# Cross attention's output with tokens on the partitions, a column of ones beside each head's values, and a transpose ahead of the projection

## What was changed

The cross output is summed with tokens on the partitions. The transposed exponentials of a chunk are now the stationary operand, and the moving operand is a table with 9 columns for each head that has keys in the chunk: its 8 value columns and a column of ones. There are 25 pairs of head and chunk, and a chunk moves 18 or 27 columns, so a tile takes 10 matmuls instead of 26. VectorE takes the reciprocal of the 16 row sums of each token and multiplies with a broadcast. Since the projection wants channels on the partitions, each item transposes its output (new group OT; four transposes into one bank) and ScalarE copies it to `oT`. The values of an A item come from ten matmuls into one bank instead of three, and one VectorE instruction masks them. The columns of ones are loaded once at the start by a DMA into both buffers of `v_flat`. `ORDER` and `BANK_TURNS` are new for all engines; the numbers of filler units and of all other units are the same.

```diff
-PAIRS = [(g, c) for g in range(GROUPS) for c in range(g * GK // P, -(-(g + 1) * GK // P))]
...
+CHUNK_HEADS = [(c * P // SK, (min((c + 1) * P, H * SK) - 1) // SK + 1) for c in range(FK)]
+PAIRS = [(h, c) for c, (first, end) in enumerate(CHUNK_HEADS) for h in range(first, end)]
+CHUNK_PAIRS = [(PAIRS.index((first, c)), PAIRS.index((end - 1, c)) + 1) for c, (first, end) in enumerate(CHUNK_HEADS)]
+OW = HD + 1
...
# ORDER["tensor"], first line of each
-        "X1 V1 X1 K2 X2 V1 X1 K1 X1 K1 V1 Z2 X1 K1 V2 X2 V1 K1 V3 X1 V1 X1 V2 K1 X1 V3 K1 V3 X1 V1 K1 X3 K1 V3 X1 K2 X2 "
+        "X1 V1 Z1 X2 Z1 X4 K17 V3 X2 V4 X3 V4 K1 V4 K1 V1 X2 V1 X2 V2 X2 K5 V3 X2 V1 P1 K1 P1 V3 P2 V1 P5 V3 X1 U1 V1 X2 "
...
# TensorE, value_units
-                    for n, (a, b) in enumerate(CHUNKS):
-                        to = opens(it, "VF", n)
-                        for c in range(a, b):
-                            start = c * P % SK
-                            last = mm(to[:, tile(c - a)], keys_in[:, s, start:start + P], wv, start=True, stop=True)
...
+                    to = opens(it, "VF")
+                    for c, (first, end) in enumerate(CHUNK_HEADS):
+                        start, pairs = c * P % SK, CHUNK_PAIRS[c]
+                        last = mm(to[:, pairs[0] * HD:pairs[1] * HD], keys_in[:, s, start:start + P], wv[:, first * HD:end * HD], start=True, stop=True)
...
+                def turn(part):
+                    some = parts(it)[part]
                     for t in some:
                         pe.wait_ge(*ps.drained(it, "O", t))
+                    to = opens(it, "OT", part)
+                    for t in some:
+                        last = tr(to[:, tile(t - some[0])], o_out[:, t], ident)
+                    last.then_inc(ps.fill(it, "OT", part), 1)
...
-                    for part in range(2):
-                        of = flat_ones if part else v_flat[:, s]
-                        for i, grp, c, first, final in OUTPUT_STEPS:
-                            last = mm(to[32 * grp:32 * grp + 32, tile(part)], of[:, i], probsT[:, tile(c)],
-                                      start=first, stop=final, tile_position=(0, 32 * grp), skip_group_check=True)
+                    for c, (first, end) in enumerate(CHUNK_HEADS):
+                        pairs = CHUNK_PAIRS[c]
+                        last = mm(to[:, first * OW:end * OW], probsT[:, tile(c)], v_flat[:, s, pairs[0]:pairs[1]].rearrange("p n w -> p (n w)"),
+                                  start=(c == 0), stop=(c == FK - 1), skip_group_check=True)
...
# ScalarE, value_units
+                def turned(part):
...
+                    act.wait_ge(*ps.full(it, "OT", part))
+                    a(oT[:, cols], ps.bank(it, "OT", part)[:, 0:len(some) * P], ACT.Copy).then_inc(ps.empty(it, "OT", part), 1)
...
# VectorE, value_units
-                    step(v.reciprocal(inv_sum, o[:, P:2 * P]))
-                    v.tensor_tensor(oT[:, tile(t)], o[:, 0:P], inv_sum, ALU.mult).then_inc(ps.empty(it, "O", t), 1)
+                    step(v.reciprocal(inv_sum, o[:, :, HD]))
+                    v.tensor_tensor(o_out[:, t].rearrange("p (h d) -> p h d", d=HD), o[:, :, 0:HD], inv_sum.unsqueeze(2).to_broadcast([P, H, HD]),
+                                    ALU.mult).then_inc(ps.empty(it, "O", t), 1)
```

More of the change, by code:

```diff
@@ L33 @@
 CHUNKS = [(0, 4), (4, 8), (8, FK)]
-PAIRS = [(g, c) for g in range(GROUPS) for c in range(g * GK // P, -(-(g + 1) * GK // P))]
-OUTPUT_STEPS = sorted(((i, g, c, c == g * GK // P, i + 1 == len(PAIRS) or PAIRS[i + 1][0] != g) for i, (g, c) in enumerate(PAIRS)),
-                      key=lambda s: (s[2] - s[1] * GK // P, s[1]))
+CHUNK_HEADS = [(c * P // SK, (min((c + 1) * P, H * SK) - 1) // SK + 1) for c in range(FK)]
+PAIRS = [(h, c) for c, (first, end) in enumerate(CHUNK_HEADS) for h in range(first, end)]
+CHUNK_PAIRS = [(PAIRS.index((first, c)), PAIRS.index((end - 1, c)) + 1) for c, (first, end) in enumerate(CHUNK_HEADS)]
+OW = HD + 1
 RING = 4
@@ L75, in value_groups @@
     if it.stage == "A":
-        yield from ([(("VF", n), 1)] for n in range(len(CHUNKS)))
+        yield [(("VF",), 1)]
     for t in range(TILES):
@@ L79, in value_groups @@
         if t == TILES // 2 and len(parts(it)) > 1:
+            yield [(("OT", 0), 1)]
+        yield [(("O", t), 1)]
+        if t == TILES // 2 and len(parts(it)) > 1:
             yield [(("Y", 0), 1)]
-        yield [(("O", t), 1)]
+    yield [(("OT", len(parts(it)) - 1), 1)]
     yield [(("Y", len(parts(it)) - 1), 1)]
@@ L132 @@
     "sync":
-        "L2 U2 Z1 U1 Z1 U2 L1 U20 L1 U2 L1 U1 Z1 U2 L1 Z1 U2 Z3 W1 Z1",
+        "Z4 L2 U4 L1 U4 L1 U20 L1 U4 L1 Z4 W1",
     "gpsimd":
[3 rows of a table removed]
[3 rows of a table added]
     "tensor":
[16 rows of a table removed]
-    "scalar":
[10 rows of a table removed]
-    "vector":
[11 rows of a table removed]
[10 rows of a table added]
+    "scalar":
[9 rows of a table added]
+    "vector":
[10 rows of a table added]
 }
 BANK_TURNS = (
[L182 to L189, removed]
+    "012345670132546666666666666666667013254670134670251330251146730254167304444442514627533057140573621045104501743777777777"
+    "774533061222745302222222222222222276145302756142735061743724350617243524061470613457061324561340726130752461307520460460"
+    "462062013627504137541376527560246702541370367032657401653270162705162305147645214532017465302741563027431560127402156421"
+    "640327513642013570462135746021357416302541630243243247516053125034726135407261354072641352067413675243167524167520341673"
+    "502450167345207777345731746651736254021574154154154743617025367052367417640156740152360170523674025613742051367134671524"
+    "671504677771751111111110466666632754103627541036275410362703627063275621370452631704523167046527065327413251734250167425"
+    "301642534257016706706711136402751360421650473216054733333333333333333333333333333333332160547773213261035426666666666666"
+    "666666613542013540127653401276543012"
 )
@@ L209, in bank_order @@
             yield from ((int(bank), *group) for bank, *group in next(streams[turn[0]]))
-WIDTHS = {"k_set": (D, 1, GH), "q_set": (D, 1), "v_set": (D, len(PAIRS) * GH * HD), "o_set": (D, 1, D),
+WIDTHS = {"k_set": (D, 1, GH), "q_set": (D, 1), "v_set": (D, len(PAIRS)), "o_set": (D, 1, D),
           "layer_set": (CH * D, 2 * HC * P, HC * D, 2 * HC, 2, D), "rot_set": (4 * TILES * LD, LAYERS * 4 * LD),
@@ L322, in build @@
         wq, bq_col = cut(q_set, WIDTHS["q_set"])
-        wv, flat_ones = cut(v_set, WIDTHS["v_set"])
+        wv, own_key = cut(v_set, WIDTHS["v_set"])
         wo, bv_col, bo_row = cut(o_set, WIDTHS["o_set"])
-        flat_ones = flat_ones.rearrange("p (c h) -> p c h", h=GH * HD)
         wqkv = sb("w_qkv", [P, LAYERS, 3 * INNER])
@@ L348, in build @@
         k_diag = sb("k_diag", [P, 2, GH, SK])
-        v_flat = sb("v_flat", [P, 2, len(PAIRS), GH * HD])
+        v_flat = sb("v_flat", [P, 2, len(PAIRS), OW])
         probs = sb("probs", [P, 2, FK * P])
@@ L353, in build @@
         oT = sb("oT", [P, S])
-        inv_sum = sb("inv_sum", [P, P])
+        inv_sum = sb("inv_sum", [P, H])
+        o_out = sb("o_out", [P, TILES, D])
         hidden = sb("hidden", [P, TILES, F])
@@ L395, in build @@
         root = {k: sb(f"root_{k}", [P, 3, TILES]) for k in "XZF"}
-        minus_half = sb("minus_half", [P, TILES])
+        minus_half = sb("minus_half", [P, 2 * LH])
         ones = oT_l[:, 0, 0:P]
@@ L409, in build @@
         ps = Banks(bank_order(), psum, [sem(f"filled{n}") for n in range(8)], [sem(f"emptied{n}") for n in range(8)])
-        ident_in, k_in, q_in, v_in, o_in = (sem(n) for n in ("ident_in", "k_in", "q_in", "v_in", "o_in"))
+        ident_in, k_in, q_in, v_in, o_in, ones_in = (sem(n) for n in ("ident_in", "k_in", "q_in", "v_in", "o_in", "ones_in"))
         masks_in, rot_in, second_in, shift_in, bias_in, wd_in = (sem(n) for n in ("masks_in", "rot_in", "second_in", "shift_in", "bias_in", "wd_in"))
@@ L490, in load_units @@
                     sp.wait_ge(*ps.full(before2(it), "K"))
-                    sp.wait_ge(*ps.full(before2(it), "VF", len(CHUNKS) - 1))
+                    sp.wait_ge(*ps.full(before2(it), "VF"))
                     sp.dma_start(keys_in[:, n], io["keys"][it.batch]).then_inc(keys_loaded[n].sem, 16)
@@ L517, in _ @@
             sp.dma_start(v_set, io["v_set"]).then_inc(v_in, 16)
+            sp.dma_start(v_flat, io["value_ones"]).then_inc(ones_in, 16)
             sp.dma_start(o_set, io["o_set"]).then_inc(o_in, 16)
@@ L551, in inverse_root @@
                 pool.wait_ge(*spread_ready[name](it, i))
-                g.tensor_tensor(root[name][:, i], spread[name][:, i], minus_half, ALU.pow).then_inc(root_ready[name].sem, 1)
+                g.tensor_tensor(root[name][:, i], spread[name][:, i], minus_half[:, 0:TILES], ALU.pow).then_inc(root_ready[name].sem, 1)
             def feed_root(stream, feed, i):
@@ L672, in value_units @@
                     pe.wait_ge(v_in, 16)
```

(107 more changed lines are left out.)

## What the kernel has to compute

```python
# stage 1: cross attention with projections
qh, kh, vh = split_heads(q @ Wq + bq), split_heads(k @ Wk + bk), split_heads(v @ Wv + bv)
attn = softmax(einsum('bhqd,bhkd->bhqk', qh, kh) / sqrt(8), axis=-1)
out = einsum('bhqk,bhkd->bhqd', attn, vh)          # then heads side by side, (4, 512, 128)
x = x + out @ Wo + bo
# stage 2: two layers of windowed self attention (8 heads of 64, window 64) and a gated FFN
# stage 3: cross attention without input projections, with a bias on the logits
weights = softmax((einsum('bhqd,bhkd->bhqk', q, k) + bias) / sqrt(8), axis=-1)
x = x + einsum('bhqk,bhkd->bhqd', weights, v) @ w_out
# stage 4: an FFN with rounded weights and activations
```

## Where the time went without the edit

| | before |
|---|---|
| median of 3 runs | 641.41 us (639.14 to 643.1) |
| span of the profiled execution (its own time is not listed apart) | 634.9 us |
| mean granted TensorE clock | 0.962 |
| TensorE busy, matmul | 564.1 us, 89% |
| VectorE busy | 552.7 us, 87% |
| ScalarE busy | 414.7 us, 65% |
| GpSimd busy | 238.7 us, 38% |

### Its profile

How to read it: one execution, slowest core, us unless ns; L and a number is a source line. 1 busy time by engine, 2 the same in 40 slices (tenths; PEclk the granted TensorE clock), 3 DMA queues, 4 the chain that set the end, 5 groups by cost and what they waited for, 6 DMA issues and landing times.

```text
span 634.9 us, 16358 instructions
## 1 busy us (share of the span) xinstructions
PE 564.1 (89%) x6371; PEld 401.6 (63%) x6376; DVE 552.7 (87%) x1278; ACT 414.7 (65%) x1061; POOL 238.7 (38%) x154
## 2 busy tenths in 40 slices
PE   5979789999999997999998999798989998997745
PEld 3666455588667765757756767674576786675633
DVE  3999999998888879889799978999978769999887
ACT  1435426785797696596686697697769964924724
POOL 1010342441524165173372347407326625514221
PEclk9999979999999999999999999998999999997876
DMA  9700010000300110020020020003001020000000
GB/s 311 313 2 9 2 34 18 10 4 1 84 2 2 34 28 1 1 59 3 5 54 2 3 59 3 2 2 105 2 3 34 13 57 2 2 18 1 2 18 17
DMA packets 12813, 20.92 MB, mean 33 GB/s; under 512 B 1473, under 2 KB 7873, under 8 KB 12609
## 3 DMA queue, kind: packets, MB, share of 16 engines
q1 hardware_dynamic: 12304, 19.63, 10.4%
q10 hardware_dynamic: 432, 0.25, 0.2%
HBM read 11.49 MB, written 1.05 MB: 20 GB/s over the span
## 4 chain that ended last, share of the span: by engine, by line
PE 54%; DVE 32%; issue 6%; ACT 6%; POOL 1%; DMA 1%; another core or an unknown queue 0%; DVEq 0%; SPq 0%; ACTq 0%
PE ps L715 8%; PE ps L777 6%; PE ps L698 5%; PE ps L871 4%; PE ps L846 3%; PE ps L664 3%; PE ps L805 3%; PE ps L817 3%; PE ps L790 3%; DVE rot_a L1309 3%; PE ps L835 3%; ACT probs_l L990 2%; PE ps L824 2%; DVE newton L1300 2%; DVE rot_a L1296 2%
## 5 line engine op out<-in xcount | busy, mean ns | idle before, releaser
L990 ACT ACTIVATE probs_l<-ps,neg_max_l 128x128 f32<-128x128 f32 x256 | 90.9, 383 | 12.1 <-DVE neg_max_l L1317 10.7
L602 POOL TENSOR_TENSOR probs_l<-probs_l,row_sum_l 128x1024 f32<-128x1024 f32 x32 | 61.6, 1925 | 96.7 <-DVE row_sum_l L1325 96.7
L595 POOL TENSOR_TENSOR rot_a<-rot_a,rot_b 128x1024 f32<-128x1024 f32 x32 | 75.9, 2372 | 43.0 <-DVE rot_b L1297 42.5
L938 ACT ACTIVATE probsT<-ps 128x512 f32<-128x512 f32 (+1 forms) x96 | 47.6, 530 | 32.7 <-PE ps L698 32.3
L777 PE MATMUL ps<-w_qkv,hT_l 128*128 128x512 f32 x128 | 66.5, 613 | 2.1 <-DVE hT_l L1281 1.4
L927 ACT ACTIVATE probs<-probs 128x1232 f32<-128x1232 f32 x32 | 39.7, 1242 | 35.4 <-DVE probs L1163 19.1
L973 ACT ACTIVATE squares<-ps 128x512 f32<-128x512 f32 x64 | 38.5, 609 | 31.0 <-PE ps L777 16.5
L990 ACT ACTIVATION_READ_ACCUMULATOR probs_l<-ps,neg_max_l 128x1 f32 x256 | 57.0, 223 | 0.0
L698 PE MATMUL ps<-ident,probs 128*128 128x128 f32 x320 | 50.5, 287 | 5.7 <-ACT probs L927 5.5
L573 POOL TENSOR_TENSOR probs<-probs,neg_max 128x1232 f32<-128x1232 f32 x16 | 36.9, 2306 | 47.8 <-DVE neg_max L1173 47.8
L1296 DVE TENSOR_TENSOR rot_a<-ps,rot 128x512 f32<-128x512 f32 x64 | 43.7, 683 | 10.7 <-ACT squares L973 10.2
(11 more groups left out here) (156 smaller groups left out, 1376.0 us busy)
## 6 DMA issues: line engine op xcount, KB each, us to landing
v_win<-v_win SPq DMA_DIRECT2D x56, 128.0 KB, 2.4
bias_t<-score_bias SPq DMA_DIRECT2D x1, 2464.0 KB, 18.1
layer_w<-layer SPq DMA_DIRECT2D x2, 900.0 KB, 10.6
w_qkv<-wqkv SPq DMA_DIRECT2D x2, 768.0 KB, 9.3
x_res<-x SPq DMA_DIRECT2D x4, 256.0 KB, 6.3
v_flat<-value_tables SPq DMA_DIRECT2D x4, 208.0 KB, 3.0
probs_l<-rot SPq DMA_DIRECT2D x1, 768.0 KB, 6.5
out<-x_res SPq DMA_DIRECT2D x3, 256.0 KB, 2.3
```

The costliest lines, as they stand in the source:

```text
L595: g.tensor_tensor(rot_a[:, t], rot_a[:, t], rot_b[:, t % 2], ALU.add).then_inc(rot_added.sem, 1)
L602: g.tensor_tensor(w, w, row_sum_l[:, t].unsqueeze(2).to_broadcast([P, LH, P]), ALU.mult).then_inc(probs_ready.sem, 1)
L938: a(probsT[:, first * P:end * P], ps.bank(it, "PT", t, n)[:, 0:(end - first) * P], ACT.Copy).then_inc(ps.empty(it, "PT", t, n), 1)
L990: last = a(probs_l[:, t % 2, tile(hd)], ps.bank(it, "S", t, half)[:, tile(c)], ACT.Exp, bias=neg_max_l[:, t, hd:hd + 1], accum_out=row_sum ...
```

## On the chip

Slower: a run takes 4.1% more time than it did.

The changed kernel takes 667.75 us (median of 4 runs, 666.11 to 682.11) against 640.27 us before: a ratio of 1.041, 95% interval 1.0349 to 1.0471. It is slower by 4%, where 2% faster was forecast. Its profiled execution took 667.28 us, with a span of 665.1 us and a mean granted clock of 0.912 (before: 634.9 us and 0.962). The one run of 682.11 us is left out of the ratio, because its clock was lower still (0.889).

The account below looks back on a forecast made before the run. TensorE (54% of the chain of waits) and VectorE (32%) share the path, VectorE leading at the ends, TensorE in the middle. Gains of 13 and 7 us less 2, 5 and 4 were netted as about 12: 629 us, range 606 to 652.

Parts of the forecast that it names:

- 0.75 us for each of 32 token tiles: VectorE's reciprocal: from 948 ns for 128x128 to about 0.2 us for 128x16, 24 us of work saved in all.
- 18 x 0.75 = 13 us off the path: Some 18 tiles where VectorE leads, at the two ends: the shorter reciprocal takes 13 us off the path.
- the prediction's terms (13 saved, 5 lost): 13 us off the path where VectorE leads; about 5 us lost to longer output steps in the other 14 tiles.
- 2.2 us for an output step of 20 passes: TensorE's output step, if loads bound it: about 2.2 us against 1.88, 0.35 us lost a tile, 11 us in all.
- The way to a slower kernel that the prediction named: Output passes: load and short matmul don't overlap, 3 us a step, kernel near 654 us; slower by over 1%: 0.22.
- 8 us of TensorE and 5 us of ScalarE: Added work in the eight items: four transposes each on TensorE and a 128x512 copy each on ScalarE.
- let 6 us of it reach the end: Transposes and copies on the path: 2 us given back at the very end, 4 us of transposes in the other 14 tiles.
- 7 us of gain on filler matmuls: TensorE-led middle: the new order keeps most filler matmuls out of it, put at 7 us back.
- 13 and 7 us gained and 2, 5 and 4 us lost: Gains: reciprocal 13, order 7; losses: turn at the end 2, longer steps 5, transposes 4; netted as about 12 us faster.

## Looking back

### Why the prediction was wrong

**The main cause is TensorE's granted clock, and the prediction had no term for it.** This is the step that failed: a change in the clock was put at nothing, without a reason. The new output step is 20 passes that each load a full 128x128 stationary operand and move only 18 or 27 columns through it. Behind the first such step the clock fell from 2.4 to 1.2 GHz while TensorE was recorded as busy without a gap, and the ten transposes that followed took 2.21 us, where ten took 1.14 us at the full clock. Near the end it fell in a wait of 2.68 us and stayed low for the last 52 us. Over the whole kernel the time at the lower level grew from 48 to 117 us. With one edit to the changed kernel, each pass moving its columns three times into copies that nobody reads, it fell to 62 us and the kernel from 667.75 to 650.73 us. In ratios to the kernel before that is 1.041 to 1.0155: 2.5 of the 4.1 per cent, about 16 us, are the clock's. The 62 us are still more than the 48 before, and what the rest costs is not shown.

The Trainium skill says in "TensorE: Matmul & The Clock Gate", Part 1 (The HAM clock gate), that the engine is throttled by default and that activity releases the throttle. The trace agrees in so far as the clock stayed up at 29 us when the same passes moved more columns (1.00 against 0.59), and adds that an engine whose records fill every microsecond can still be given the lower level.

**The saving on VectorE was real, and little of it reached the end.** The prediction counted 0.75 us for each of 32 token tiles and took 13 us of it off the path, because VectorE led at both ends. The reciprocal did fall from 948 to 251 ns, and VectorE's busy time from 552.7 to 527.2 us. But TensorE took over the lead at both ends, where it had been only 3 to 4 us behind in stretches of 30 and 50 us, and VectorE now waits 20.2 us ahead of that reciprocal, where it waited 3.7 us. So the term "18 x 0.75 = 13 us off the path" failed too, and not by the clock alone: with the columns moved three times VectorE still waits 14.0 us there. With the turn left out as well, the kernel came to 1.0042 of the kernel before, and the old output step in the same order to 1.0070: some 2 us for the saving less the longer passes, with intervals that overlap, where the prediction's terms (13 saved, 5 lost) make 8.

**The length of a pass was right.** Forecast were 2.2 us for an output step of 20 passes, set by the load; in the chain of waits 2.14 us is the shortest measured at the full clock, 107 ns a pass, against 1.88 us for the old step. With three times the columns it was 2.17 us, so the load does set it. The Trainium skill has, in "TensorE: Matmul & The Clock Gate", LDWEIGHTS (loading the stationary operand), a load time in ns of the number of columns over 1.2, by which 107 ns is the estimate for 128; at the full clock the passes of this trace agree. At the lower level the step took 4.42 us. The way to a slower kernel that the prediction named, loads that don't overlap with short matmuls at 3 us a step, is not what happened: steps that long stood only where the clock fell or was low.

**The turn was sized about right.** The prediction had 8 us of TensorE and 5 us of ScalarE for the transposes and the copies of the output, and let 6 us of it reach the end. With the columns moved three times, leaving this turn out gained 1.1%, about 7 us, between runs on two chips. In the changed kernel as it is, leaving it out gained nothing (669.27 against 667.75 us): the time at the lower level rose to 129 us.

**The order gave nothing back, as far as it was tested.** The prediction put 7 us of gain on filler matmuls that the new order keeps out of the middle. The old output step in the new order took 643.12 us against 639.29 us before, 0.7% slower (0.33 to 1.07%), with small changes to the values and to `oT` besides. What the order does for the new step alone is not shown.

**The sum was added up wrongly.** Its terms, 13 and 7 us gained and 2, 5 and 4 us lost, make 9 us and not 12. That would have been 632 us in place of 629, which is 3 us of a miss of 39.

Together: 0.4% are left with the turn out and the columns moved three times; the turn adds 1.1%, the clock 2.5%. They were measured one on top of the other, and not all on one chip.

### What to carry to other kernels

Before counting fewer or shorter matmuls as a gain, ask what each pass will move for the load it pays: where the load set the length, as here, a step with 18 or 27 columns a pass took as long as one with 54 or 81, and the kernel lost about 16 us to the lower clock with the short ones. Read the granted clock in one-microsecond windows behind the changed step, beside TensorE's busy share, and don't expect a busy engine to be a fast one. Where the clock is the suspect, a kernel that gives TensorE more columns under the same loads tells it from the order, the waits and the added work.

### What was not expected of the hardware

- The granted clock fell to 0.50 while matmul records filled each microsecond (1.00 busy at 27 to 31 us), and did not fall at that place when the same passes moved three times the columns.
- Near the end the clock fell in both kernels, in a wait of 2.68 us or just behind one of 2.42 us. With 18 or 27 columns a pass it stayed low for the last 52 us; with 54 or 81 it was back at 1.00 between 611 and 623 us.
- Taking TensorE work away (the transposes of the turn) lengthened the time at the lower level from 117 to 129 us and left the kernel no faster.
- The same 20 passes took 2.14 us with 18 or 27 columns and 2.17 us with 54 or 81. So the columns lay under the loads.
